# Tail of a four-layer kernel: two rounding steps on ScalarE, and the last layer's odd gate and up products in two other banks

## The chip, the cores and the metric

The kernel is one program on one core of a Trainium2 chip. The metric is the device time of one launch in microseconds (us). The engines of the core each work through their own list of instructions in order and wait for each other through semaphores: TensorE (PE, with its weight loads PEld), VectorE (DVE), ScalarE (ACT), GpSimd (POOL), and SyncE (SP), which issues most DMA transfers. TensorE writes its products into PSUM, which has eight banks of 128 partitions by 512 float32 numbers.

## The reference

x has 4 x 512 tokens of 512 channels. Each of four layers adds a feed-forward block of a conditioned copy of x. The change touches only the last two layers (L2 and L3); cut to what matters they are:

```python
z = cond_ref(x, fside, fside, w, u, cond)      # sigmoid(x) times a ratio that does not depend on x
# L2: both factors of a product are quantised; h has 2048 columns
act_quant  = lambda x: clip(round(x * s), -128, 127) / s,  s = 127 / max(|x|, per token)
h = gelu(act_quant(z) @ weight_quant(w1).T + b1)
x = x + act_quant(h) @ weight_quant(w2).T + b2
# L3: blocks of 32 columns share an exponent; each number is rounded to a tiny float
z = cond_ref(x, ...)
inter = silu(q_act(z) @ q_w(w_gate).T) * (q_act(z) @ q_w(w_up).T)      # 2048 columns
x = x + q_act(inter) @ q_w(w_down).T
```

The kernel rounds to an integer by adding the constant MAGIC = 12582912 in float32 (which drops the fraction) and subtracting it again.

## The kernel before, in words

The first three quarters of the program compute the conditioning and layers L0 and L1. The last part, the tail (`tail_sp`, `tail_dve`, `tail_act`, `tail_pool`, `tail_pe`), does L2 and L3. It works on 16 tiles of 128 tokens in a software pipeline of five stages: in pass t (from -1 to 18) stage A works on tile t+1, B on tile t, C on t-1, D on t-2, E on t-3. Passes 3 to 14 hold all five stages; passes 3 to 12 are a hardware loop of two bodies.

- A: transpose z of L2 (`z2T`) and x plus bias (`xcol`) on TensorE, evict x (L731), scale and round z (`tq` L618, `qz` L620), transpose it (L812) and evict it as `qzT` (L761).
- B: first product of L2 in four chunks of 512 columns (L831) into the two banks `bh[0]` and `bh[1]` in turn; VectorE adds the bias (`hh`, L632), ScalarE applies Gelu (L743), VectorE takes the row maximum (L624). Then rounding: ScalarE scales and adds MAGIC (L758, two halves of 1024), VectorE subtracts it and caps at 127 (`qh`, L673). TensorE transposes `qh` (L812), ScalarE evicts `qhT` (L768), and the second product follows (L887, 16 matmuls), whose result VectorE adds to x (L703).
- C: z of L3 is made (L655), its block scales (L657 to L661); POOL scales it (`mzi`, L792), VectorE converts it (`mz8`, L668), POOL scales back (`mzb`, L796), TensorE transposes it, ScalarE evicts `mzT` (L764).
- D: four chunks k of gate (L861, one bank `bg`) and up (L865, one bank `bu`) products; ScalarE applies Silu to the gate (L754), VectorE multiplies by up (`it`, L650) and takes block maxima of each half (L677); then block scales (L681 to L685) and the conversion (L687 to L700 on VectorE, L799 and L803 on POOL).
- E: transposes of `ib`, eviction (L747), the down product (L853, 16 matmuls), and the addition to x (L664).

The order on each engine is written out by hand in `body`. In stage D TensorE's gate chunk k waits until Silu of chunk k-1 has read `bg` (`s_sl3`), and up chunk k until the multiplication of chunk k-1 has read `bu` (`s_gv`). On VectorE the multiplication of chunk 0 is followed by stage C's four small steps, the addition L664, then `qh` of the first half, the multiplication of chunk 1, `qh` of the second half, the maximum L677, the multiplication of chunk 2, `mz8`, the multiplication of chunk 3. ScalarE's short ACTIVATEs on `warm` (L738, L749, L770) load the table of Gelu, Silu and Sigmoid ahead of their use.

`own_a` makes VectorE wait for its own step through the semaphore `s_ca`, `at_least` is a wait that is left out where its value is not positive. `Fori` is the hardware loop.

Of the kernel before, what the change touches and what calls it, by code (L numbers as in the profile page):

```python
# [12 lines left out]
F32 = mybir.dt.float32  # L13
# [9 lines left out]
P = 128  # L23
# [37 lines left out]
def adaln_ffn_kernel(nc, A, out):  # L61
# [245 lines left out]
    bi = [sb(f"bi{u}", [P, F // BLOCK], F32) for u in range(4)]  # L307
    magic = sb("magic", [P, 1], F32)
    warm = sb("warm", [P, 3], F32)
# [222 lines left out]
    ALLX = 4 * (NOUT + 4)  # L532
    CA, CB, CC = 4, 3, 3

# [58 lines left out]
    def tail_dve(v):  # L593
        v.wait_ge(s_x, ALLX)
        v.memset(magic[:, :], MAGIC).then_inc(s_mg, 1)

        def body(t, slot, stages):
# [13 lines left out]
            def quantise_z():  # L611

                v.wait_ge(s_t1, a + 1)
                own_a(v.tensor_reduce(sa[:, 0:1], bz_t[:, :], AX.X, ALU.max, apply_absolute_value=True))
                own_a(v.tensor_scalar(sa[:, 1:2], sa[:, 0:1], 1e-5, 1.0 / 127.0, ALU.max, ALU.mult))
                v.tensor_scalar(sa[:, 4:5], sa[:, 1:2], wmean[:, 0:1], None, ALU.mult)
                own_a(v.reciprocal(sa[:, 2:3], sa[:, 1:2]))
                own_a(v.tensor_scalar(tq[:, :], bz_t[:, :], sa[:, 2:3], MAGIC, ALU.mult, ALU.add))  # L618
                at_least(v, s_t3, a)
                v.tensor_scalar(qz[:, :], tq[:, :], MAGIC, 127.0, ALU.subtract, ALU.min).then_inc(s_qz, 1)  # L620

# [6 lines left out]
            if "B" in stages:  # L628
                for k in range(HC):
                    v.wait_ge(s_hp, HC * i + k + 1)  # L630
                    hk = hh[:, k * D:(k + 1) * D]
                    v.scalar_tensor_tensor(hk, bh[k % 2][:, :], sb2[:, 4:5], b1b[:, k * D:(k + 1) * D], ALU.mult, ALU.add).then_inc(s_hv, 1)  # L632
                    if k:
                        gelu_max(k - 1)
                    if k == 2 and "A" in stages:
                        quantise_z()
# [7 lines left out]
            for k in range(HC):  # L644
                if "D" in stages:
                    if k == 0:
                        at_least(v, s_i8, 2 * d)
                    v.wait_ge(s_sl3, HC * d + k + 1)
                    v.wait_ge(s_up, HC * d + k + 1)
                    v.tensor_tensor(it[:, k * D:(k + 1) * D], sl[k % 2][:, :], bu[:, :], ALU.mult).then_inc(s_gv, 1)  # L650
                if "C" in stages and k == 0:
# [13 lines left out]
                if "C" in stages and k == 2:  # L665
                    v.wait_ge(s_mzi, c + 1)
                    alone(v, s_passed["dve"])
                    v.tensor_scalar(mz8[:, :], mzi[:, :], 7.5 / 64, -7.5 / 64, ALU.min, ALU.max, saturate=False).then_inc(s_mz8, 1)  # L668
                if "B" in stages and k < 2:
                    part = slice(k * HH, (k + 1) * HH)  # L670
                    v.wait_ge(s_ht, 2 * i + k + 1)
                    at_least(v, s_t4, 2 * i)
                    v.tensor_scalar(qh[:, part], hh[:, part], MAGIC, 127.0, ALU.subtract, ALU.min).then_inc(s_qh, 1)  # L673
                if "D" in stages and k % 2:
# [32 lines left out]
    def tail_act(act):  # L707
# [14 lines left out]
        def body(t, slot, stages):  # L722
# [16 lines left out]
            for k in range(HC):  # L739
# [4 lines left out]
                if "E" in stages and k in (0, 2):  # L744
                    u = k // 2
                    act.wait_ge(s_t8, 2 * e + u + 1)
                    act.activation(ibT[:, u * HT:(u + 1) * HT, :].rearrange("p c t -> p (c t)"), bf(bq), ACT.Copy).then_inc(s_e8, 1)  # L747
            if "D" in stages:
                act.activation(warm[:, 1:2], magic[:, 0:1], ACT.Silu)  # L749
            for k in range(HC):  # L750
                if "D" in stages:
                    act.wait_ge(s_gp, HC * d + k + 1)
                    at_least(act, s_gv, HC * d + k - 1)
                    act.activation(sl[k % 2][:, :], bg[:, :], ACT.Silu).then_inc(s_sl3, 1)  # L754
                if "B" in stages and k < 2:
                    part = slice(k * HH, (k + 1) * HH)
                    act.wait_ge(s_hs, i + 1)
                    act.activation(hh[:, part], hh[:, part], ACT.Identity, bias=magic[:, 0:1], scale=stB[:, 12:13]).then_inc(s_ht, 1)  # L758
            if "A" in stages:
                act.wait_ge(s_t3, a + 1)  # L760
# [46 lines left out]
    def tail_pe(pe):  # L807
# [7 lines left out]
        def body(t, slot, stages):  # L815
# [8 lines left out]
            for k in range(HC):  # L824
                if "B" in stages:
                    if k == 0:
                        pe.wait_ge(s_e3, i + 1)
                        pe.wait_ge(s_wT, 16)
                    at_least(pe, s_hv, HC * i + k - 1)
                    for q in range(C):  # L830
                        mm = pe.matmul(bh[k % 2][:, :], qzT[:, q, :], w1T[:, q, k * D:(k + 1) * D], start=(q == 0), stop=(q == C - 1))  # L831
# [23 lines left out]
            if "D" in stages:  # L855
                pe.wait_ge(s_e6, d + 1)
                pe.wait_ge(s_wT, 16 * 4)
                for k in range(HC):
                    at_least(pe, s_sl3, HC * d + k)
                    for q in range(C):  # L860
                        mm = pe.matmul(bg[:, :], mzT[:, q, :], gT[:, q, k * D:(k + 1) * D], start=(q == 0), stop=(q == C - 1))  # L861
                    mm.then_inc(s_gp, 1)
                    at_least(pe, s_gv, HC * d + k)
                    for q in range(C):
                        mm = pe.matmul(bu[:, :], mzT[:, q, :], uT[:, q, k * D:(k + 1) * D], start=(q == 0), stop=(q == C - 1))  # L865
                    mm.then_inc(s_up, 1)
# [1459 lines left out]
```

## Time and profile before

| | us |
|---|---|
| median of 3 runs (lowest, highest) | 2299.79 (2296.23, 2306.43) |
| the profiled execution's own time | 2305.84 |
| its span on the core | 2304.1 |
| tail with all five stages, passes 3 to 14 (1854.86 to 2210.19) | 355.33 |
| passes 15 to 18 (2210.19 to 2304.1) | 93.91 |

The span runs from the first to the last instruction that the profiler recorded. A pass is taken from the start of TensorE's transposes of `z2T` to the same point of the next pass. The tail's passes 1 to 18 run from 1800.73 to 2304.1, so about a fifth of the span.

### The profile page before, as it was taken

To read this page: it belongs to the slowest core of one execution; us is meant where nothing else is said; L and a number is where in the kernel's file an instruction comes from. 1 tells how busy PE (TensorE), PEld (TensorE's weight loads), DVE (VectorE), ACT (ScalarE), POOL (GpSimd) and SP (SyncE) were. 2 spreads that over 40 slices of the span, in tenths; PEclk is the share of its full clock that TensorE was granted. 3 is DMA by queue.
4 is the path that set the end of the run, shared out by engine and by line. 5 is a ranking of instruction groups with operands and counts; after the bars stand their busy time and mean duration, and the time that the engine had idled before them with its cause. 6 is when DMAs were issued, how large, how long until landed. Compare 5 with 4: busy or idle time off the path is not lost.

```text
span 2304.1 us, 26631 instructions
## 1 busy us (share of the span) xinstructions
PE 1805.0 (78%) x7588; PEld 1179.1 (51%) x7588; DVE 1703.4 (74%) x2863; ACT 1108.6 (48%) x1730; POOL 623.3 (27%) x447
## 2 busy tenths in 40 slices
PE   2121999977999999996879898988876388777775
PEld 2111887764444444445767777766654233333332
DVE  7898796886889999994645476767664487888874
ACT  7787212112777777773321234343113466666652
POOL 0211221573444444444311000000000132222222
PEclk6555999988999999998989999999987799999997
DMA  5633221125998777828010131221425200000000
GB/s 171 230 124 104 82 66 46 15 36 141 264 263 240 181 192 190 245 56 283 30 34 1 51 98 58 84 86 54 121 65 127 70 19 28 27 27 27 19 10 14
DMA packets 211964, 229.10 MB, mean 99 GB/s; under 512 B 64351, under 2 KB 139758, under 8 KB 211712
## 3 DMA queue, kind: packets, MB, share of 16 engines
q1 hardware_dynamic: 191824, 193.89, 27.3%
q0 software_dynamic: 20016, 33.73, 7.5%
q8 instruction: 56, 0.92, 0.2%
q14 instruction: 68, 0.56, 0.1%
HBM read 250.82 MB, written 73.73 MB: 141 GB/s over the span
## 4 chain that ended last, share of the span: by engine, by line
PE 35%; DVE 28%; DMA 11%; issue 11%; ACT 10%; SPq 2%; POOL 2%; ACTq 0%; DVEq 0%; POOLq 0%
PE bank L2203 10%; PE bank L2094 5%; PE bank L2218 4%; PE bank L2108 2%; DMA zg<-zrow,slot_token 2%; DMA wt<-in_L_ffn_w_dram 2%; PE bank L887 2%; PE bank L865 2%; PE bank L2199 1%; PE bank L812 1%; PE bank L853 1%; DVE XT L1296 1%; DVE nf L1176 1%; DVE wv L1315 1%; PE bank L2130 1%
## 5 line engine op out<-in xcount | busy, mean ns | idle before, releaser
L2203 PE MATMUL bank<-ring_all,zTs 128*128 x640 | 291.3, 598 | 5.4 <-issue 5.1
L1998 POOL DMA_INDIRECT acc<-oe,slot_token x80 | 136.7, 1709 | 236.9 <-ACT oe L1778 229.2
L2203 PEld LDWEIGHTS bank<-ring_all,zTs 128*128 128x128 f32 x640 | 115.9, 191 | 125.9 <-issue 125.9
L2218 PE MATMUL bank<-ring_all,hTs 128*128 x320 | 151.0, 594 | 1.1 <-DVE hTs L1479 1.0
L2276 PE MATMUL bank<-W0h,Zh 128*128 128x512 f32 x256 | 106.7, 417 | 22.5 <-DVE cwb L1564 11.6
L2276 PE MATMUL bank<-W1h,Zh 128*128 128x512 f32 x256 | 104.5, 408 | 20.6 <-DVE cwb L1564 11.5
L2051 PE MATMUL bank<-ident,sg 128*128 128x128 f32 x64 | 17.7, 432 | 118.4 <-DVE sg L1255 118.4
L2276 PE MATMUL bank<-W0h,Zl 128*128 128x512 f32 x256 | 104.8, 409 | 0.0
L2276 PE MATMUL bank<-W0l,Zh 128*128 128x512 f32 x256 | 104.2, 407 | 0.0
L2276 PE MATMUL bank<-W1l,Zh 128*128 128x512 f32 x256 | 102.6, 401 | 0.0
L2276 PE MATMUL bank<-W1h,Zl 128*128 128x512 f32 x256 | 102.5, 400 | 0.0
L865 PE MATMUL bank<-uT,mzT 128*128 128x512 bf16 x256 | 74.0, 416 | 34.2 <-DVE it L650 34.1
L1991 POOL DMA_INDIRECT zg<-zrow,slot_token x80 | 90.4, 1131 | 32.6 <-issue 22.6
L1922 POOL TENSOR_TENSOR W0l<-raw,W0h 128x1024 fp32r<-128x1024 f32 x18 | 45.0, 2502 | 199.0 <-ACT W0h L1633 191.4
L1922 POOL TENSOR_TENSOR W1l<-raw,W1h 128x1024 fp32r<-128x1024 f32 x17 | 41.3, 2429 | 190.7 <-ACT W1h L1633 190.7
L650 DVE TENSOR_TENSOR it<-sl,bank 128x512 f32<-128x512 f32 x64 | 43.6, 682 | 57.8 <-PE bank L865 50.3
L2094 PE MATMUL bank<-Zh,W1h 128*128 128x512 f32 x192 | 78.1, 407 | 9.2 <-DVE prb L1367 4.6
L2094 PE MATMUL bank<-Zh,W0h 128*128 128x512 f32 x192 | 77.6, 404 | 9.6 <-DVE sg L1290 4.1
L1296 DVE TENSOR_TENSOR XT<-XT,bank 128x512 f32<-128x512 f32 x96 | 61.7, 682 | 29.0 <-PE bank L2108 28.9
L1720 ACT ACTIVATE sg<-bank 128x512 f32<-128x512 f32 x48 | 28.4, 591 | 110.6 <-PE bank L2094 81.6
L2051 PE MATMUL bank<-ident,nat 128*128 128x128 f32 x128 | 31.3, 418 | 63.1 <-DMA nat<-in_x_dram 45.8
L861 PE MATMUL bank<-gT,mzT 128*128 128x512 bf16 x256 | 73.5, 414 | 8.5 <-ACT sl L754 8.5
(404 smaller groups left out, 5247.9 us busy)
## 6 DMA issues: line engine op xcount, KB each, us to landing
ring_all<-in_L_ffn_we_dram SPq DMA_DIRECT2D x240, 512.0 KB
wt<-in_L_ffn_w_dram SPq DMA_DIRECT2D x64, 256.0 KB
ratios<-ro SPq DMA_DIRECT2D x48, 256.0 KB, 2.4
acc<-zero SPq DMA_DIRECT2D x2, 4096.0 KB, 18.6
back<-acc SPq DMA_DIRECT2D x32, 256.0 KB
r<-ratios SPq DMA_DIRECT2D x32, 256.0 KB, 3.1
raw<-in_L_ffn_ws_dram SPq DMA_DIRECT2D x24, 256.0 KB, 3.4
ek<-fek SPq DMA_DIRECT2D x18, 256.0 KB, 3.3
```

Source lines behind the costliest of these rows:

```text
L861: mm = pe.matmul(bg[:, :], mzT[:, q, :], gT[:, q, k * D:(k + 1) * D], start=(q == 0), stop=(q == C - 1))
L865: mm = pe.matmul(bu[:, :], mzT[:, q, :], uT[:, q, k * D:(k + 1) * D], start=(q == 0), stop=(q == C - 1))
L887: mm = pe.matmul(bo[:, :], qhT[:, q, :], w2T[:, q, :], start=(q == 0), stop=(q == F // P - 1))
L1296: v.tensor_tensor(xt, xt, obk[d][:, :], ALU.add).then_inc(s_x, 1)
L1922: g.tensor_tensor(W[par][1][:, rows:rows + 2, :], raw[q % 2][:, :, :], W[par][0][:, rows:rows + 2, :].bitcast(F32), ALU.subtract).then_inc ...
L1991: g.indirect_dma_start(out=zg[t % NG][:, :], out_offset=None, in_=zrow, in_offset=bass.IndirectOffsetOnAxis(ap=slot_token[:, t:t + 1], axi ...
L1998: g.indirect_dma_start(out=accs[t % 2], out_offset=bass.IndirectOffsetOnAxis(ap=slot_token[:, t:t + 1], axis=0), in_=oe[t % 3][:, :], in_o ...
L2051: mm = pe.transpose(dst[:, q * P:(q + 1) * P], src(q), ident[:, :])
L2094: last = pe.matmul(hbk[m][k][:, :], W[par][w][:, c, k * HU + m * P:k * HU + (m + 1) * P], Z[act][:, c, tt * S:(tt + 1) * S], start=(c == 0 ...
L2203: mm = pe.matmul(hbk[1][t % 2][:, :], zTs[t % 2][:, c, :], weights(c), start=(c == 0), stop=(c == C - 1))
L2218: mm = pe.matmul(obk[1 + t % 2][:, :], hTs[t % 2][:, m, :], weights(C + m), start=(m == 0), stop=(m == 1))
L2276: mm = pe.matmul(quad[i % 4][:, :], Z[act][:, c, ti * P:(ti + 1) * P], W[par][w][:, c, :], start=(c == 0 and (w, act) == PASSES[0]), stop= ...
```

## The change

It has two parts.

1. Rounding moves to ScalarE. `tq` (scale and add MAGIC) and `qz` (subtract MAGIC) of stage A are now two ACTIVATEs that follow the last Gelu and stand ahead of the Silu table load; between them ScalarE waits for its own result. `qh` is two ACTIVATEs, one after Silu of chunk 2, one after Silu of chunk 3. The cap at 127 is dropped with them. `magic` gets a second column, -MAGIC.
2. In stage D the gate products of chunks 1 and 3 go to `bh[0]` and their up products to `bh[1]`, the banks of stage B's first product. Gate and up chunk k now wait for chunk k-2's readers, and odd chunks for VectorE's last two reads of `bh` in this pass (`s_hv`). Stage B's first two chunks of the next pass wait for Silu and the multiplication of chunk 3.

```diff
     def tail_dve(v):
...
                 own_a(v.reciprocal(sa[:, 2:3], sa[:, 1:2]))
-                own_a(v.tensor_scalar(tq[:, :], bz_t[:, :], sa[:, 2:3], MAGIC, ALU.mult, ALU.add))
-                at_least(v, s_t3, a)
-                v.tensor_scalar(qz[:, :], tq[:, :], MAGIC, 127.0, ALU.subtract, ALU.min).then_inc(s_qz, 1)
...
             if "B" in stages:
                 for k in range(HC):
                     v.wait_ge(s_hp, HC * i + k + 1)
+                    if k == 0:
+                        at_least(v, s_qh, 2 * i)
...
-                    v.tensor_tensor(it[:, k * D:(k + 1) * D], sl[k % 2][:, :], bu[:, :], ALU.mult).then_inc(s_gv, 1)
+                    v.tensor_tensor(it[:, k * D:(k + 1) * D], sl[k % 2][:, :], (bu, bh[1])[k % 2][:, :], ALU.mult).then_inc(s_gv, 1)
...
-                if "B" in stages and k < 2:
-                    part = slice(k * HH, (k + 1) * HH)
-                    v.wait_ge(s_ht, 2 * i + k + 1)
-                    at_least(v, s_t4, 2 * i)
-                    v.tensor_scalar(qh[:, part], hh[:, part], MAGIC, 127.0, ALU.subtract, ALU.min).then_inc(s_qh, 1)
...
     def tail_act(act):
...
+            if "A" in stages:
+                act.wait_ge(s_ca, CA * a + 3)
+                act.activation(tq[:, :], bz_t[:, :], ACT.Identity, bias=magic[:, 0:1], scale=stA[1 - slot][:, 2:3]).then_inc(s_mg, 1)
+                act.wait_ge(s_mg, a + 2)
+                at_least(act, s_t3, a)
+                act.activation(qz[:, :], tq[:, :], ACT.Identity, bias=magic[:, 1:2]).then_inc(s_qz, 1)
             if "D" in stages:
                 act.activation(warm[:, 1:2], magic[:, 0:1], ACT.Silu)
             for k in range(HC):
                 if "D" in stages:
                     act.wait_ge(s_gp, HC * d + k + 1)
                     at_least(act, s_gv, HC * d + k - 1)
-                    act.activation(sl[k % 2][:, :], bg[:, :], ACT.Silu).then_inc(s_sl3, 1)
+                    act.activation(sl[k % 2][:, :], (bg, bh[0])[k % 2][:, :], ACT.Silu).then_inc(s_sl3, 1)
...
+                if "B" in stages and k >= 2:
+                    part = slice((k - 2) * HH, (k - 1) * HH)
+                    act.wait_ge(s_ht, 2 * i + k - 1)
+                    at_least(act, s_t4, 2 * i)
+                    act.activation(qh[:, part], hh[:, part], ACT.Identity, bias=magic[:, 1:2]).then_inc(s_qh, 1)
...
     def tail_pe(pe):
...
                     at_least(pe, s_hv, HC * i + k - 1)
+                    if "E" in stages and k < 2:
+                        at_least(pe, (s_sl3, s_gv)[k], HC * e + 4)
...
                 for k in range(HC):
-                    at_least(pe, s_sl3, HC * d + k)
+                    at_least(pe, s_sl3, HC * d + k - 1)
+                    if "B" in stages and k % 2:
+                        at_least(pe, s_hv, HC * i + 3)
                     for q in range(C):
-                        mm = pe.matmul(bg[:, :], mzT[:, q, :], gT[:, q, k * D:(k + 1) * D], start=(q == 0), stop=(q == C - 1))
+                        mm = pe.matmul((bg, bh[0])[k % 2][:, :], mzT[:, q, :], gT[:, q, k * D:(k + 1) * D], start=(q == 0), stop=(q == C - 1))
                     mm.then_inc(s_gp, 1)
-                    at_least(pe, s_gv, HC * d + k)
+                    at_least(pe, s_gv, HC * d + k - 1)
+                    if "B" in stages and k % 2:
+                        at_least(pe, s_hv, HC * i + 4)
                     for q in range(C):
-                        mm = pe.matmul(bu[:, :], mzT[:, q, :], uT[:, q, k * D:(k + 1) * D], start=(q == 0), stop=(q == C - 1))
+                        mm = pe.matmul((bu, bh[1])[k % 2][:, :], mzT[:, q, :], uT[:, q, k * D:(k + 1) * D], start=(q == 0), stop=(q == C - 1))
                     mm.then_inc(s_up, 1)
```

The order of instructions changes on two engines; TensorE's rows stay in their order and only their waits change. The first place is ScalarE in a pass with all stages, from the last Gelu (`hh<-hh`) to the eviction of `qzT`. Before:

```order
L743 ACTIVATE hh<-hh 128x512
L749 ACT_TABLE_LOAD
L749 ACTIVATE warm<-magic 128x1
L754 ACTIVATE sl_274<-bank 128x512
L758 ACTIVATE hh<-hh,magic,stB 128x1024
L754 ACTIVATE sl_275<-bank 128x512
L758 ACTIVATE hh<-hh,magic,stB 128x1024
L754 ACTIVATE sl_274<-bank 128x512
L754 ACTIVATE sl_275<-bank 128x512
L761 ACTIVATE qzT<-bank 128x512
```

The same place after the change (lines have moved: Gelu is L739, Silu L756, the first rounding step of `hh` L760, `qzT` L768):

```order
L739 ACTIVATE hh<-hh 128x512
L746 ACTIVATE tq<-bank,magic,stA_265 128x512
L749 ACTIVATE qz<-tq,magic 128x512
L751 ACT_TABLE_LOAD
L751 ACTIVATE warm<-magic 128x1
L756 ACTIVATE sl_274<-bank 128x512
L760 ACTIVATE hh<-hh,magic,stB 128x1024
L756 ACTIVATE sl_275<-bank 128x512
L760 ACTIVATE hh<-hh,magic,stB 128x1024
L756 ACTIVATE sl_274<-bank 128x512
L765 ACTIVATE qh<-hh,magic 128x1024
L756 ACTIVATE sl_275<-bank 128x512
```

Two ACTIVATEs have come between the last Gelu and the Silu table load, and `qh` of the two halves behind the third and the fourth Silu. The second `qh` and then the eviction of `qzT` follow the last row shown.

The second place is VectorE in the same pass, from the addition of stage E to the fourth multiplication. Before:

```order
L664 TENSOR_TENSOR XT<-bank,XT 128x4x128
L673 TENSOR_SCALAR qh<-hh 128x1024
L650 TENSOR_TENSOR it<-sl_275,bank 128x512
L673 TENSOR_SCALAR qh<-hh 128x1024
L677 TENSOR_REDUCE bi_284<-it 128x32
L650 TENSOR_TENSOR it<-sl_274,bank 128x512
L668 TENSOR_SCALAR mz_270<-mzi 128x512
L650 TENSOR_TENSOR it<-sl_275,bank 128x512
```

After the change (the multiplication is L651, the maximum L673, `mz8` L669):

```order
L665 TENSOR_TENSOR XT<-bank,XT 128x4x128
L651 TENSOR_TENSOR it<-sl_275,bank 128x512
L673 TENSOR_REDUCE bi_284<-it 128x32
L651 TENSOR_TENSOR it<-sl_274,bank 128x512
L669 TENSOR_SCALAR mz_270<-mzi 128x512
L651 TENSOR_TENSOR it<-sl_275,bank 128x512
```

The two `qh` steps are gone, and the maximum now stands directly behind the multiplication whose result it reads.

## Rows read from the trace of the kernel before

**Rows 1.** The page, part 1: busy time of each engine, share, instructions.
```profile
PE 1805.0 (78%) x7588; PEld 1179.1 (51%) x7588; DVE 1703.4 (74%) x2863; ACT 1108.6 (48%) x1730; POOL 623.3 (27%) x447
```

**Rows 2.** Windows, one pass each: length, busy PE, PEld, DVE, ACT, POOL, granted clock, DMA.
```profile
1854.86:1883.54 28.68, 22.49 (x134) 10.92 (x133) 24.40 (x42) 19.02 (x29) 8.18 (x5) 1.00 0.10 29
...
1942.93:1974.17 31.24, 25.27 (x133) 11.84 (x132) 24.10 (x42) 19.03 (x29) 8.18 (x5) 0.89 0.09 25
...
2002.85:2032.53 29.68, 23.75 (x134) 11.41 (x133) 24.37 (x42) 18.91 (x29) 8.18 (x5) 0.94 0.09 27
2032.53:2061.19 28.66, 22.52 (x134) 10.90 (x132) 24.38 (x42) 19.03 (x29) 8.17 (x5) 1.00 0.10 27
...
2180.53:2210.19 29.66, 23.71 (x133) 11.37 (x132) 24.38 (x42) 17.34 (x24) 6.96 (x4) 0.94 0.06 19
```

**Rows 3.** Timeline of PE, pass 9: start, us, work, idle before and its releaser.
```profile
2051.56 1.04 PE L865 MATMUL bank<-uT,mzT 128*128 128x512 bf16 x4 [2.33 <-DVE it L650]
...
2055.48 0.40 PE L812 MATMUL bank<-identb,mzb 128*128 128x128 bf16 x4 [0.33 <-POOL mzb L796]
...
2057.74 3.61 PE L887 MATMUL bank<-w2T,qhT 128*128 128x512 bf16 x16 [0.48 <-ACT qhT L768]
2061.19 0.60 PE L812 MATMUL bank<-ident,z2T 128*128 128x128 f32 x4
```

**Rows 4.** Timeline of DVE, pass 9.
```profile
2041.88 0.75 DVE L618 TENSOR_SCALAR tq<-bank,stA 128x512 f32<-128x512 f32 x1
2042.66 0.43 DVE L620 TENSOR_SCALAR qz<-tq 128x512 bf16<-128x512 f32 x1
2043.00 0.74 DVE L632 SCALAR_TENSOR_TENSOR hh<-bank,stA,b1b 128x512 f32<-128x512 f32 x1
...
2049.64 1.27 DVE L673 TENSOR_SCALAR qh<-hh 128x1024 bf16<-128x1024 f32 x1
2050.83 0.67 DVE L650 TENSOR_TENSOR it<-sl,bank 128x512 f32<-128x512 f32 x1
2051.43 0.68 DVE L673 TENSOR_SCALAR qh<-hh 128x1024 bf16<-128x1024 f32 x1
2052.03 1.21 DVE L677 TENSOR_REDUCE bi<-it 128x32 f32<-128x1024 f32 x1
...
2053.76 0.41 DVE L668 TENSOR_SCALAR mz<-mzi 128x512 fp8e4<-128x512 f32 x1
2055.03 0.69 DVE L650 TENSOR_TENSOR it<-sl,bank 128x512 f32<-128x512 f32 x1 [0.86 <-PE bank L865]
...
2061.78 1.23 DVE L700 TENSOR_TENSOR ib<-i,bi 128x1024 bf16<-128x1024 fp8e4 x1 [0.18 <-DVE i L695]
```

**Rows 5.** Timeline of ACT, pass 9.
```profile
2043.78 0.63 ACT L743 ACTIVATE hh<-hh 128x512 f32<-128x512 f32 x1 [2.24 <-DVE hh L632]
2044.43 1.28 ACT L749 ACT_TABLE_LOAD   x1
...
2045.83 0.58 ACT L754 ACTIVATE sl<-bank 128x512 f32<-128x512 f32 x1
2046.31 1.23 ACT L758 ACTIVATE hh<-hh,magic,stB 128x1024 f32<-128x1024 f32 x1
```

**Rows 6.** Timeline of POOL, pass 9.
```profile
2049.32 1.05 POOL L792 TENSOR_TENSOR mzi<-z,bz 128x512 f32<-128x512 f32 x1 [11.03 <-DVE bz L661]
...
2054.38 1.05 POOL L796 TENSOR_TENSOR mzb<-mz,bz 128x512 bf16<-128x512 fp8e4 x1 [4.01 <-DVE mz L668]
```

**Rows 7.** Timeline of PE, passes 0, 1 and 8: the start of pass 1, and slow products.
```profile
1779.89 5.27 PE L887 MATMUL bank<-w2T,qhT 128*128 128x512 bf16 x16 [0.35 <-ACT qhT L768]
1800.73 1.11 PE L812 MATMUL bank<-ident,z2T 128*128 128x128 f32 x4 [15.57 <-POOL z2T L781]
1823.12 4.15 PE L887 MATMUL bank<-w2T,qhT 128*128 128x512 bf16 x16 [0.27 <-ACT qhT L768]
...
2021.81 1.53 PE L865 MATMUL bank<-uT,mzT 128*128 128x512 bf16 x4 [2.25 <-DVE it L650]
```

More of the change, by code:

```diff
@@ L307, in adaln_ffn_kernel @@
     bi = [sb(f"bi{u}", [P, F // BLOCK], F32) for u in range(4)]
-    magic = sb("magic", [P, 1], F32)
+    magic = sb("magic", [P, 2], F32)
     warm = sb("warm", [P, 3], F32)
@@ L532, in adaln_ffn_kernel @@
     ALLX = 4 * (NOUT + 4)
-    CA, CB, CC = 4, 3, 3
+    CA, CB, CC = 3, 3, 3
     def passes(engine, body):
@@ L594, in tail_dve @@
         v.wait_ge(s_x, ALLX)
-        v.memset(magic[:, :], MAGIC).then_inc(s_mg, 1)
+        v.memset(magic[:, 1:2], -MAGIC)
+        v.memset(magic[:, 0:1], MAGIC).then_inc(s_mg, 1)
         def body(t, slot, stages):
@@ L613, in quantise_z @@
                 v.wait_ge(s_t1, a + 1)
+                at_least(v, s_qz, a - 1)
                 own_a(v.tensor_reduce(sa[:, 0:1], bz_t[:, :], AX.X, ALU.max, apply_absolute_value=True))
```

## The prediction
> **What bounds the kernel now.** I read the page's busy times first [rows 1]: no engine is full over the span (TensorE 78%, VectorE 74%), so the question is which waits follow each other where the change is made. Then I cut the tail into passes, from one start of the `z2T` transposes to the next, and asked for the windows [rows 2]: twelve passes with all five stages run from 1854.86 to 2210.19, 355.33 us or 29.61 each. Of the twelve, four have a granted clock of 1.00 and take 28.66 to 28.68; six have 0.94 and take about 29.7; two have 0.89 and take about 31.2. In a pass of 28.66 TensorE is busy 22.52, VectorE 24.38, ScalarE 19.03 and POOL 8.17. So nothing is full here either, VectorE is nearest, and a chain through several engines sets the pass.
>
> Third, the timelines of pass 9 (2032.53 to 2061.19, full clock), read backwards from its end. The next pass begins when the second product of L2 is through: it starts at 2057.74 and the `z2T` transposes follow 3.45 later [rows 3]. It waits for `qhT`, ScalarE's eviction, which stands behind the eviction of `mzT`, which needs the transpose of `mzb` at 2055.48 [rows 3]; from that transpose to the product are 2.26. The transpose waits for POOL's `mzb` (2054.38, 1.05 long) [rows 6], that for VectorE's `mz8` at 2053.76 [rows 4], and `mz8` waited for nothing but VectorE's own list. In this list stand, from 2049.64 on, `qh`, a multiplication, `qh`, the maximum and a multiplication, without a pause [rows 4]. Further back, VectorE's first multiplication waits for Silu of chunk 0 (2045.83), that for the table load (2044.43) and the last Gelu (2043.78), which had waited 2.24 for VectorE's bias addition [rows 5]; the addition came right behind `tq` and `qz` [rows 4]. TensorE itself stands still for 2.33 before the up product of chunk 2, because the one bank for up is not read yet [rows 3], but it makes up for it: VectorE's fourth multiplication waits only 0.86 for its product [rows 4].
>
> **The change part by part.** *`tq` and `qz`.* VectorE loses the time from 2041.88 to 2043.00, 1.12 us [rows 4]. The bias addition and the last Gelu come 1.12 earlier, the Gelu at 2042.66. Behind it ScalarE now does both steps before the table load. No row shows them there; the nearest is Silu, 512 columns from PSUM in 0.58 [rows 5], and I take 0.58 and 0.60, with 0.1 for the wait on its own result. The load begins at 2042.66 + 0.63 + 1.28 = 2044.57 instead of 2044.43: 0.14 late. At best it is 0.1 early; at worst, if the addition is held by something else and does not come earlier, 1.26 late.
>
> *`qh`.* On VectorE the first half takes 1.19 of the list (2049.64 to 2050.83), the second 0.60 (2051.43 to 2052.03) [rows 4]. The maximum then stands right behind the multiplication it reads and must wait for its end: 0.67 + 0.04 instead of the 0.60 after which an unrelated step may start, 0.11 lost. So `mz8` comes 1.19 + 0.60 - 0.11 = 1.68 earlier, less 0.14 from above: 1.54. The first `qh` was 1.27 long and the second 0.68 for the same shape; the first ran beside POOL's `mzi` (2049.32 to 2050.37) [rows 4, 6].
>
> The Trainium skill (SBUF — State Buffer, on the two separate sides) says that VectorE in its two-port modes and GpSimd take a shared port pair as an exclusive lock. The trace agrees so far: 1.27 beside POOL, 0.68 without. By that rule the multiplication that now starts beside `mzi` is free, as it has one input in PSUM; were it held until POOL's end, each pass would lose some 0.6 and the time would be about 2279.
>
> On ScalarE the two `qh` are priced by the rounding step of the same size, 1.23 [rows 5]. From Silu of chunk 0 at 2045.97 on it has four Silus at about 0.5 and four steps of 1.23, so it is through at 2052.9, and with `qzT` (0.6) at 2053.5. The `mzb` transpose now comes at 2055.48 - 1.54 = 2053.94. So the 2.5 us are hidden behind VectorE and POOL, with 0.4 to spare; if each ran twice as long, `mzT` would be 2 us late. Silu of chunk 3 ends near 2051.8, before VectorE wants it at 2052.6.
>
> *Two banks more.* The up product of chunk 2 now waits for the first multiplication (2046.5) and does not stall; that of chunk 3 waits for the second, which ends near 2050.5, when TensorE arrives there. So the fourth multiplication is taken up right behind `mz8`, at 2052.6 instead of 2055.03, and the block scaling of `it` with `ib` (2061.78) comes 2.4 earlier [rows 4]. The next pass starts only 1.5 earlier, so this branch has more room than before. The waits on `s_hv` are met some 3 us before the odd chunks come, and those for the next pass's first chunks some 7 us before. VectorE's two new waits are as early: `qh` is finished at 2052.9, and behind that wait stands the next tile's first bias addition, in the next pass; the one on `s_qz` is for a tile before. No transfer and no step of POOL changes its place; SP's loads and stores wait for results that only come sooner. Extra waits in TensorE's list I cost at nothing; behind the waiting matmuls stand only transposes that wait longer for `mzb`.
>
> *The sum of a pass.* 28.66 - 1.54 = 27.1 at full clock. The clock is the unknown. Today it adds 29.61 - 28.66 = 0.95 per pass. A slow stretch begins just after the stall before the up product: in pass 8 four matmuls took 1.53 instead of 1.04 behind an idle time of 2.25 [rows 3, 7]. This stall goes, but TensorE finishes stage D at about 2051.5 and waits 2.4 for `mzb`, then has only short transposes before the second product. A fall of the clock would now hit that product, which is on the chain: 5.27 instead of 3.61, 1.66 more [rows 3, 7]. Bounds per pass are 0 and 1.66; I take 0.7, between today's 0.95 and none, since TensorE stands still less in all. A pass: 27.8; twelve passes: 12 x (29.61 - 27.8) = 21.7.
>
> The other passes: pass 1 starts at 1800.73 after TensorE has waited 15.57 for a transfer-bound `z2T` [rows 7], so what passes -1 and 0 gain or lose is absorbed (there `qh` on ScalarE makes pass 0 some 2 us longer). Passes 1, 2 and 15 hold stages B and C and should gain about 1.5 each, 16 and 17 have only the better banks, an estimate of 0.8 each: 6 together, with bounds 0 and 9.
>
> Sum: 21.7 + 6 = 28 off the profiled execution (2305.84, span 2304.1). That execution is 6 above the median 2299.79; the passes should be the same in both, so I take 28 off the median: 2272.
>
> **The rivals.** (1) *The low clock moves onto the second product in every pass.* For it: it now comes after the longest quiet stretch of TensorE, and the product took 5.27 and 4.15 in passes 0 and 1 [rows 7]. Against it: in pass 9 it kept full clock behind 2.3 us of short transposes and waits [rows 3]. Price 1.66: a pass of 28.8, 12 x 0.8 + 6 = 16 off, 2284. The Trainium skill (TensorE: Matmul & The Clock Gate, on psum-queue depth-cycling) describes products that go round PSUM banks with small pauses between groups and a clock that falls and rises again; the change goes round more banks, and by that rule the time would be this rival's.
>
> (2) *Full clock in all passes.* The stall behind which the slow stretches began is gone. A pass of 27.1, 30 + 8 = 38 off, 2262.
>
> (3) *ScalarE becomes the bound.* `tq` and `qz` come where VectorE's saving doesn't arrive, or `qh` holds up `mzT`. Against it: 0.4 us to spare and the 2.24 idle before the last Gelu [rows 5]. Price 1.1 per pass and for the others too, about 16: 2288, hardly to be told from no change.
>
> (4) *Slower.* The clock falls during the wait for `mzb` and stays low through the second product and into the next pass. Its place is the second product (3.45 at full clock, 6.9 at half) and two chunks of the next (0.86 each more): 5.2 per pass, a pass of 32.3, 12 x 2.7 - 6 = 26 more: 2326. It decides from 2.5 per pass on, the 29.61 - 27.1 that the chain gives. Against it: no pass of the twelve lost more than 31.23 - 28.66 = 2.6 to the clock [rows 2].
>
> **How the numbers follow.** Forecast 0.60, (1) 0.18, (2) 0.13, (3) 0.06, (4) 0.03. A difference of 0.5% (11.5 us) is what a measurement of this kernel can tell from no change. Faster by more: forecast, (1) and (2), 0.91; within: (3), 0.06; slower: (4), 0.03. The range runs from just under (2) to just over (1), 2259 to 2286.
>
> **What would show it.** In the changed profile: the idle time of TensorE before the up product, 2.33, is gone, and there is one of 2 to 2.5 before the `mzb` transpose. On VectorE `mz8` begins 2.3 to 2.6 us after the second multiplication's place in the list, where today it is 4.1 (2053.76 - 2049.64) [rows 4]. The Silu table load begins within 0.2 of its old distance from the pass's start (11.9). Passes at clock 1.00 take 27.0 to 27.3. The prediction is wrong if these passes take over 28, if ScalarE's `qh` run over 1.3, or if the second product takes over 5 in most passes.

## The result, and the profile after

The changed kernel took 2278.36 us, the median of four runs (2275.14 to 2280.90), against 2302.61 before: a ratio of 0.9897, 95% interval 0.9868 to 0.9925. On another chip, six runs of it against the kernel before gave 0.9896 (0.9874 to 0.9919). It is faster by 1%, and 6 us slower than the forecast of 2272. The profiled execution took 2277.54 (span 2275.8), 28.3 less than the profiled one before.

The forecast's sum was 28, so it came out as forecast, but its parts did not. Cut in the same way at the starts of the `z2T` transposes:

| stretch | before | after | difference | forecast |
|---|---|---|---|---|
| up to the start of pass 1 | 1800.73 | 1793.49 | -7.2 | 0 |
| passes 1, 2 | 54.13 | 51.31 | -2.8 | -3.0 |
| passes 3 to 14 | 355.33 | 346.15 | -9.2 | -21.7 |
| passes 15 to 18 | 93.91 | 84.85 | -9.1 | -3.1 |

The first row belongs to no part of the change: the tail begins some 5 us earlier in this execution, and pass 1 waits for its transfer all the same. In the profiles of the twelve runs below pass 1 starts anywhere between 1793.70 and 1801.40, with no order by kernel, so a row of this size comes from execution to execution. From pass 1 on the two profiles differ by 21.1. What is to be explained is the third row, and the fourth. Of the twelve full passes none has the granted clock 1.00. Up to pass 12 they alternate between 0.94 and 0.89, as these two do (windows of the changed kernel: the stretch, its length, then busy time of PE, PEld, DVE, ACT, POOL, the granted clock and the DMA):

```profile
1989.34:2019.25 29.91, 24.91 (x133) 12.05 (x132) 22.25 (x39) 22.30 (x33) 8.18 (x5) 0.89 0.09 26
2019.25:2047.40 28.15, 23.27 (x133) 11.91 (x132) 21.19 (x38) 22.14 (x33) 8.18 (x5) 0.94 0.10 28
```

VectorE has lost 2 to 3 us of work per pass and ScalarE has 3 more [rows 2]. Over the whole span they are busy 1657.6 and 1161.0, against [rows 1] (the page of the changed kernel, part 1):

```profile
PE 1802.7 (79%) x7588; PEld 1186.3 (52%) x7588; DVE 1657.6 (73%) x2800; ACT 1161.0 (51%) x1794; POOL 628.6 (28%) x447
```

The timeline of PE in these two passes (start, us, work, idle before it and its releaser), which answers to [rows 3]:

```profile
1996.37 0.62 PE L819 MATMUL bank<-identb,ib 128*128 128x128 bf16 x8 [1.95 <-ACT ibT L743]
1996.83 1.81 PE L840 MATMUL bank<-w1T,qzT 128*128 128x512 bf16 x4
1998.43 4.56 PE L862 MATMUL bank<-dT,ibT 128*128 128x512 bf16 x16
...
2012.18 0.40 PE L819 MATMUL bank<-identb,mzb 128*128 128x128 bf16 x4 [2.06 <-POOL mzb L803]
...
2014.27 5.14 PE L900 MATMUL bank<-w2T,qhT 128*128 128x512 bf16 x16 [0.31 <-ACT qhT L775]
...
2037.47 1.04 PE L878 MATMUL bank<-uT,mzT 128*128 128x512 bf16 x4 [0.22 <-DVE it L651]
...
2040.91 0.40 PE L819 MATMUL bank<-identb,mzb 128*128 128x128 bf16 x4 [2.17 <-POOL mzb L803]
2041.14 1.96 PE L819 MATMUL bank<-identb,qh 128*128 128x128 bf16 x16
2043.25 4.32 PE L900 MATMUL bank<-w2T,qhT 128*128 128x512 bf16 x16 [0.16 <-ACT qhT L775]
2047.40 0.60 PE L819 MATMUL bank<-ident,z2T 128*128 128x128 f32 x4
```

The stall of 2.33 before an up product is gone; before the `mzb` transpose there are now 2.06 and 2.17 of idle time where there was 0.33. Behind it the second product of L2, which the next pass waits for, takes 5.14 and 4.32 in place of 3.61 [rows 3]. In every other pass the down product is slow too, behind a wait of 1.95 for `ibT`. The granted clock in short windows through the second product of the first of these passes shows its level: half of full speed, then full speed.

```profile
2014.27:2015.50 1.23, 1.23 (x3) 0.40 (x4) 1.06 (x2) 1.21 (x2) 1.23 (x1) 0.50 0.00 0
2015.50:2016.50 1.00, 1.00 (x4) 0.43 (x3) 1.00 (x1) 0.99 (x2) 1.00 (x1) 0.50 0.00 0
...
2017.50:2018.50 1.00, 1.00 (x6) 0.49 (x5) 0.97 (x1) 0.00 (x0) 0.00 (x0) 1.00 0.00 0
```

VectorE in the second of these two full passes, against [rows 4]:

```profile
2028.68 0.75 DVE L633 SCALAR_TENSOR_TENSOR hh<-bank,stA,b1b 128x512 f32<-128x512 f32 x1
...
2036.74 0.68 DVE L651 TENSOR_TENSOR it<-sl,bank 128x512 f32<-128x512 f32 x1
2037.45 1.22 DVE L673 TENSOR_REDUCE bi<-it 128x32 f32<-128x1024 f32 x1
...
2039.18 0.42 DVE L669 TENSOR_SCALAR mz<-mzi 128x512 fp8e4<-128x512 f32 x1
```

and ScalarE in the same pass, against [rows 5]:

```profile
2030.00 0.76 ACT L746 ACTIVATE tq<-bank,magic,stA 128x512 f32<-128x512 f32 x1
2030.80 0.72 ACT L749 ACTIVATE qz<-tq,magic 128x512 bf16<-128x512 f32 x1
2031.54 1.28 ACT L751 ACT_TABLE_LOAD   x1
...
2036.63 1.15 ACT L765 ACTIVATE qh<-hh,magic 128x1024 bf16<-128x1024 f32 x1
```

From the pass's start at 2019.25 the bias addition comes after 9.43 (10.47 before), the table load after 12.29 (11.90), `mz8` after 19.93 (21.23). The lists moved as the forecast said; TensorE's clock took most of it back.

### The profile page after: what moved, and what is told of

It is laid out like the page before. It is cut to its first block, busy times and chain, and to the rows that moved or that the text cites. A ratio compares the mean times of both kernels' runs of the same rounds, so it can differ in the third digit from the quotient of the medians.

```text
span 2275.8 us, 26727 instructions
## 1 busy us (share of the span) xinstructions
PE 1802.7 (79%) x7588; PEld 1186.3 (52%) x7588; DVE 1657.6 (73%) x2800; ACT 1161.0 (51%) x1794; POOL 628.6 (28%) x447
## 4 chain that ended last, share of the span: by engine, by line
PE 32%; DVE 27%; DMA 12%; issue 11%; ACT 11%; POOL 4%; SPq 2%; ACTq 0%; POOLq 0%; DVEq 0%
PE bank L2216 9%; PE bank L2107 5%; PE bank L2231 4%; DMA zg<-zrow,slot_token 3%; PE bank L900 3%; DMA wt<-in_L_ffn_w_dram 2%; PE bank L862 2%; POOL slots L1973 2%; PE bank L2121 2%; DMA acc<-oe,slot_token 1%; PE bank L819 1%; DVE XT L1309 1%; PE bank L2212 1%; DVE nf L1189 1%; DVE wv L1328 1%
## 5 line engine op out<-in xcount | busy, mean ns | idle before, releaser
L1733 ACT ACTIVATE sg<-bank 128x512 f32<-128x512 f32 x48 | 28.3, 591 | 112.1 <-PE bank L2107 80.5
L651 DVE TENSOR_TENSOR it<-sl,bank 128x512 f32<-128x512 f32 x64 | 43.5, 679 | 55.4 <-PE bank L878 40.8
L1309 DVE TENSOR_TENSOR XT<-XT,bank 128x512 f32<-128x512 f32 x96 | 61.4, 681 | 28.3 <-PE bank L2121 28.1
L633 DVE SCALAR_TENSOR_TENSOR hh<-bank,stA,b1b 128x512 f32<-128x512 f32 x64 | 47.9, 748 | 40.5 <-PE bank L840 38.9
L2064 PEld LDWEIGHTS bank<-ident,sg 128*128 128x128 f32 x64 | 11.7, 218 | 124.2 <-DVE sg L1268 124.2
```

Source lines behind the costliest of these rows:

```text
L1309: v.tensor_tensor(xt, xt, obk[d][:, :], ALU.add).then_inc(s_x, 1)
L2064: mm = pe.transpose(dst[:, q * P:(q + 1) * P], src(q), ident[:, :])
```

## Experiments

My theory after the first look: the rounding takes 1.3 us out of the chain of a pass, and TensorE's quiet stretch, now in front of the `mzb` transpose, puts the low clock on the second product. The rival: the new banks add a wait that shows only in the chain. Pass means below are of the eleven passes 3 to 13 of the profiled execution, from one start of the `z2T` transposes to the next; in this measure the kernel before has 29.61 and the changed one 28.99. Ratios are to the kernel before on the same chip, five rounds each, with their 95% intervals.

### The two parts apart

`rounding_only` is the changed kernel with the one bank for gate and one for up of the kernel before:

```
-  mm = pe.matmul((bu, bh[1])[k % 2][:, :], mzT[:, q, :], ...
+  mm = pe.matmul(bu[:, :], mzT[:, q, :], ...
-  at_least(pe, s_gv, HC * d + k - 1)    # and the waits on s_hv, E's two waits
+  at_least(pe, s_gv, HC * d + k)        # the same for gate: bg, s_sl3
```

> The changed kernel with its first part alone: tq, qz and qh on ScalarE, but gate and up products in one bank each, with the waits of before. The list theory (the shorter list of VectorE ahead of mz8 is what shortens a pass, the banks are not on that chain): a pass at full clock takes 27.3 to 27.6, against 28.66 before and some 27.4 by the chain of the changed kernel; TensorE still stands before the up product of chunk 2, about 1.1 instead of 2.33, and for less time before the mzb transpose. Twelve passes 333 to 346, the kernel 2267 to 2283. The rival (TensorE's stalls for a free bank are what counts): no gain without the banks, 2295 to 2305.

`banks_only` is the kernel before with only these bank edits.

> The kernel before with the second part alone: odd gate and up chunks in the two banks of L2's first product, all rounding on VectorE as before. The list theory: mz8 stays where it was, so a pass at full clock stays at 28.6 to 28.7; only passes 16 and 17 gain about 1 each, and the clock may move a little: 2290 to 2306. The rival (the stall of 2.33 before the up product is worth its length): 12 x 2.3 less, 2270 to 2280.

Measured: 0.9864 (0.9839 to 0.9889) for the rounding alone, 1.0007 (0.999 to 1.0024) for the banks alone. The rounding carries the whole gain; its ratio alone is below the 0.9897 of both together, though the intervals overlap. The windows of two passes of `rounding_only`:

```profile
1967.76:1995.46 27.70, 22.14 (x132) 10.99 (x132) 21.63 (x38) 22.26 (x33) 8.17 (x5) 1.00 0.10 28
1995.46:2024.34 28.88, 23.60 (x131) 11.42 (x133) 21.64 (x38) 22.38 (x33) 8.17 (x5) 0.94 0.10 27
```

and of `banks_only`:

```profile
2007.60:2038.63 31.03, 24.52 (x130) 12.21 (x132) 23.90 (x41) 19.06 (x29) 8.14 (x5) 0.89 0.09 25
2038.63:2069.05 30.42, 24.05 (x132) 12.38 (x133) 25.07 (x42) 18.82 (x29) 8.26 (x6) 0.89 0.09 26
```

Eight of the eleven passes of `rounding_only` have clock 1.00 and take 27.70, a little over what I expected; the mean is 28.02. In `banks_only` none has 1.00 and the mean is 30.70; I had expected 28.6 to 28.7 at full clock and only a small move of the clock. Its time stays that of the kernel before because what the eleven passes lose, about 12, is mostly won back from pass 14 on (115.92 against 123.57). PE in a pass of each, `rounding_only` first:

```profile
1989.47 0.40 PE L819 MATMUL bank<-identb,mzb 128*128 128x128 bf16 x4 [0.33 <-POOL mzb L803]
1990.19 1.10 PE L819 MATMUL bank<-identb,qh 128*128 128x128 bf16 x16 [0.33 <-ACT qzT L768]
1992.01 3.61 PE L894 MATMUL bank<-w2T,qhT 128*128 128x512 bf16 x16 [0.72 <-ACT qhT L775]
```

```profile
2061.59 0.61 PE L812 MATMUL bank<-identb,mzb 128*128 128x128 bf16 x4 [2.65 <-POOL mzb L796]
2061.99 2.00 PE L812 MATMUL bank<-identb,qh 128*128 128x128 bf16 x16
2064.25 4.96 PE L893 MATMUL bank<-w2T,qhT 128*128 128x512 bf16 x16 [0.27 <-ACT qhT L768]
```

With one bank TensorE's last products come late, it idles 0.33 before the `mzb` transpose and the product behind takes 3.61. With two banks it is early, idles 2.65, and the same product takes 4.96. These two kernels differ in the rounding too, but each pair that differs in the banks alone shows the same: 0.33 and 3.61 in `rounding_only` against 2.17 and 4.32 in the changed kernel, and 0.33 and 3.61 in the kernel before [rows 3] against 2.65 and 4.96 here. So the banks move a quiet stretch to where a low clock costs most.

### Filling the wait

If the low clock is the cost, work for TensorE in that wait should bring it back without touching the chain. `fill_mzb` puts eight products of 512 columns into the bank `bo`, which nobody reads at that time, in front of the `mzb` transpose:

```
+  if "B" in stages and "E" in stages:
+      pe.wait_ge(s_yo, e + 1)
+      for _ in range(8):
+          pe.matmul(bo[:, :], w1T[:, 0, 0:P], w1T[:, 0, 0:D], start=True, stop=True)
   pe.wait_ge(s_mz, c + 1)
```

> The changed kernel, and in the passes with stages B and E TensorE makes 8 products of 128x512 into the bank bo, which nobody reads, while it waits for mzb (idle 2.1 to 2.3 there). They are 8 x 0.216 = 1.7 us at full clock, and only fill the wait. The clock theory (the low clock in the second product of L2 comes from this idle stretch and costs 0.8 to 1.5 a pass): the product takes 3.6 instead of 4.3 to 5.1, passes 27.4 where nothing else falls, twelve passes 330 to 340, the kernel 2262 to 2272. The rival (the clock falls anyway, or the pass is long for another reason): 2275 or more, since extra products can only delay.

`fill_both` has seven more before the second `ib` transposes:

```
+  if "B" in stages:
+      pe.wait_ge(s_x2, min(t, NT) if isinstance(t, int) else t)
+      for _ in range(7):
+          pe.matmul(bo[:, :], w1T[:, 0, 0:P], w1T[:, 0, 0:D], start=True, stop=True)
   pe.wait_ge(s_ibg, e + 1)
```

> As fill_mzb, and 7 more such products into bo in the other wait of a pass, before the second transposes of ib (idle 1.9, behind which every second pass shows a slow down product). The clock theory: all twelve passes at a granted clock of 1.00 and 27.3 to 27.5 us, together 328 to 331, the kernel 2256 to 2263, without any instruction of the computation changed. The rival (pass lengths of 28.2 and 29.9 have a cause other than the clock, such as ScalarE's list or VectorE's): 2275 or more.

Measured: 0.9816 (0.9792 to 0.984) and 0.9804 (0.9779 to 0.9828). In both all eleven passes have clock 1.00 and the mean is 27.21. Two windows of `fill_mzb`:

```profile
1957.43:1984.64 27.21, 23.49 (x140) 11.91 (x141) 21.60 (x38) 21.95 (x33) 8.19 (x5) 1.00 0.11 29
1984.64:2011.85 27.21, 23.28 (x139) 11.90 (x141) 21.59 (x38) 21.93 (x33) 8.18 (x5) 1.00 0.10 29
```

and its PE at the place in question:

```profile
1979.10 0.40 PE L819 MATMUL bank<-identb,mzb 128*128 128x128 bf16 x4 [0.45 <-POOL mzb L803]
1979.33 0.61 PE L819 MATMUL bank<-identb,qh 128*128 128x128 bf16 x8
1980.27 0.61 PE L819 MATMUL bank<-identb,qh 128*128 128x128 bf16 x8 [0.33 <-ACT mzT L771]
1981.19 3.61 PE L904 MATMUL bank<-w2T,qhT 128*128 128x512 bf16 x16 [0.31 <-ACT qhT L775]
```

Work that computes nothing takes 1.78 us off each pass (28.99 to 27.21). This shows that the clock, not a wait of the new banks, costs the difference: the rival falls. The second filling found nothing left to win in these passes, so it told no more than the first: the wait for `ibT`, 1.87 to 2.04, still stood in all eleven passes of `fill_mzb`, and their clock was 1.00.

A row also gives what the banks are worth once the clock is full: 27.70 with one bank, 27.21 with two. The 0.49 lies behind the `mzb` transpose: from it to the product are 2.54 with one bank (1989.47 to 1992.01) and 2.09 with two (1979.10 to 1981.19). With one bank Silu of chunk 3 waits 1.41 for its gate product, `qh` and `qzT` come late behind it, and the `qh` transposes wait for `qzT`. That is the prediction's rival (3) in part: with one bank `qh` on ScalarE does hold up the chain.

### Is it the filling alone?

The same work in the kernel before could give the same. `before_fill` has eight such products in the stall before the up product of chunk 2; `banks_fill` is `banks_only` with eleven before the `mzb` transpose.

```
+  if k == 2 and "B" in stages and "E" in stages:
+      pe.wait_ge(s_yo, e + 1)
+      for _ in range(8):
+          pe.matmul(bo[:, :], w1T[:, 0, 0:P], w1T[:, 0, 0:D], start=True, stop=True)
   at_least(pe, s_gv, HC * d + k)
```

> The kernel before, with 8 products of 128x512 into bo, which nobody reads, in TensorE's stall of 2.33 before the up product of chunk 2. The clock theory (today's 0.95 per pass over the 28.66 comes from this stall): the up and gate products behind it stay at full clock, passes with a clock of 0.94 and 0.89 become rare or vanish, the mean over passes 3 to 13 goes from 29.6 to 28.7 to 29.0, the kernel 6 to 11 less than before. The rival (the other wait of 1.95, before the second ib transposes, is as guilty): the mean stays above 29.2.

> The second part alone (odd chunks in the banks of L2's first product, all rounding on VectorE), with 11 products of 128x512 into bo in the wait for mzb, 2.65 long in the run of the second part alone. It takes the clock out of the comparison. The list theory (a second bank pair does not shorten the chain, which runs through VectorE's list to mz8): all passes at clock 1.00 and 28.5 to 28.7, as the full-clock passes of before. The rival (the banks do shorten the pass and the low clock alone hid it): 27.5 or less. The kernel 2275 to 2290 by the first.

Measured: 0.9951 (0.9936 to 0.9967), passes 28.92 in the mean; and 0.993 (0.9913 to 0.9947), passes 28.88. Both stay far from 27.21: filling gives clock back, and only the rounding shortens the chain by more than 0.2. One window of `banks_fill` below full clock, one at full clock:

```profile
1934.53:1964.51 29.98, 25.94 (x145) 12.63 (x144) 24.30 (x42) 18.95 (x29) 8.18 (x5) 0.94 0.09 26
1964.51:1993.00 28.49, 24.24 (x145) 12.19 (x143) 24.38 (x42) 18.69 (x29) 8.18 (x5) 1.00 0.10 28
```

At full clock the banks shorten the old chain by 28.67 - 28.49 = 0.18. In neither kernel do all passes have 1.00, as I had expected of `banks_fill`: two of the eleven of `before_fill` have 0.94, and three of `banks_fill`. PE in such a pass of `before_fill`:

```profile
1941.82 1.00 PE L812 MATMUL bank<-identb,ib 128*128 128x128 bf16 x8 [1.95 <-ACT ibT L747]
1942.62 1.91 PE L831 MATMUL bank<-w1T,qzT 128*128 128x512 bf16 x4
1944.33 4.10 PE L853 MATMUL bank<-dT,ibT 128*128 128x512 bf16 x16
```

The wait of 1.95 for `ibT` is a second place where the clock can fall; the other nine passes have a wait of 1.87 to 2.04 there and kept 1.00. That called for the filling there to be tried again where some passes are slow.

### Which rounding is worth moving

`tq` and `qz` on ScalarE delay the table load by 0.39, more than I forecast. `qh_banks` leaves these two on VectorE, moves `qh` alone, and keeps the banks; `qh_banks_fill` has the eight products too.

```
-  CA, CB, CC = 3, 3, 3
+  CA, CB, CC = 4, 3, 3
+  own_a(v.tensor_scalar(tq[:, :], bz_t[:, :], sa[:, 2:3], MAGIC, ALU.mult, ALU.add))
+  v.tensor_scalar(qz[:, :], tq[:, :], MAGIC, 127.0, ALU.subtract, ALU.min).then_inc(s_qz, 1)
-  act.activation(tq[:, :], bz_t[:, :], ACT.Identity, bias=magic[:, 0:1], scale=...)
-  act.activation(qz[:, :], tq[:, :], ACT.Identity, bias=magic[:, 1:2]).then_inc(s_qz, 1)
```

> The changed kernel with tq and qz back on VectorE in their old place: only qh on ScalarE, and the two banks. The list theory: mz8 comes 1.68 earlier than before as in the changed kernel, but the Silu table load is not 0.39 late, so the chain at full clock is 27.0 (changed kernel: 27.2 with the wait filled). With the low clock of the changed kernel, 1.3 to 1.8 a pass: mean 28.3 to 28.8, the kernel within 5 of the changed one, rather below. The rival (VectorE's 1.12 for tq and qz is part of the gain): mean 29.5 or more, 2290.

> qh_banks with the 8 products of fill_mzb in the wait for mzb. The clock and list theories together: every pass at clock 1.00 and 26.9 to 27.1, against 27.21 in fill_mzb, the kernel 1 to 4 below fill_mzb, 2258 to 2265. The rival (tq and qz on VectorE lengthen the list as much as they did before): 28.0 or more per pass, 2270 and above.

Measured: 0.989 (0.9872 to 0.9907), passes 28.65; and 0.9825 (0.9808 to 0.9842), passes 27.25. Windows of `qh_banks_fill`:

```profile
1988.00:2014.82 26.82, 23.43 (x141) 11.90 (x140) 22.67 (x40) 20.54 (x31) 8.18 (x5) 1.00 0.10 29
...
2041.64:2070.02 28.38, 25.11 (x141) 12.43 (x140) 22.66 (x40) 20.91 (x31) 8.18 (x5) 0.94 0.10 28
```

At full clock a pass takes 26.82, 0.39 less than with all three on ScalarE, which is the 0.39 by which the load was late. With `qh` on ScalarE and the banks in place, moving `tq` and `qz` as well is thus a loss. Three of the eleven passes were at 0.94, where I had expected 1.00 in all, each with a slow down product behind the wait for `ibT`, so the mean (27.25) hides the gain. The one pass of `qh_banks` that kept 1.00 without any filling took 26.81: the filling changes nothing in the chain but the clock.

### The last runs

All on one chip: the changed kernel again, the rounding alone again, and two kernels with every wait filled. `qh_banks_fill_both` is `qh_banks_fill` with the seven products before the second `ib` transposes; `fill_all` has products in the waits of the last passes too:

```
+  if "B" not in stages and (k or t > 16):
+      pe.wait_ge(s_x2, NT)
+      pe.wait_ge(s_yo, e)
+      for _ in range(6 if k else {17: 22, 18: 30}[t]):
+          pe.matmul(bo[:, :], w1T[:, 0, 0:P], w1T[:, 0, 0:D], start=True, stop=True)
```

> The changed kernel once more, on one chip with the run of its first part alone. In the profiles a pass took 28.99 with the banks and 28.02 without them, and what follows pass 13 took 112 with and 119 without. If both hold in the timed runs, the two kernels differ by 11 - 7 = 4 or less, the changed one the slower: 0.987 to 0.991 of before. If the clock's share differs from execution to execution, no difference.

> The first part alone once more, beside the changed kernel on one chip: 0.985 to 0.989 of before, 2 to 6 below the changed kernel, if the banks' loss to the clock in passes 3 to 14 is larger than their gain in the last passes; equal or above it if not.

> qh_banks_fill with 7 more products into bo in the wait before the second ib transposes, where three of its passes still lost 1.57 to a slow down product. The clock theory: all passes at clock 1.00 and 26.8, together 295 for passes 3 to 13, the kernel 4 to 6 below qh_banks_fill, 0.979 to 0.981 of before. The rival (the slow down product has another cause): some passes of 28.4 remain.

> qh_banks_fill_both and, in the last three passes, which have no stage B, 22 and 30 products into bo in the long waits before the first ib transposes of passes 17 and 18, and 6 before the second ones. The clock theory: the down products of passes 17 and 18 go from about 5.0 to 3.6, the end is 2 to 4 shorter, 0.977 to 0.980 of before. The rival (the products delay the transposes or the clock stays low): no gain or 1 to 3 more.

| kernel | median us | ratio to before (95%) | mean pass |
|---|---|---|---|
| before | 2305.28 | | 29.61 (first profile) |
| changed | 2281.31 | 0.9896 (0.9874 to 0.9919) | 28.97 |
| rounding alone | 2273.31 | 0.9868 (0.9847 to 0.9888) | 27.80 |
| `qh_banks_fill_both` | 2258.01 | 0.9793 (0.9771 to 0.9814) | 26.82 |
| `fill_all` | 2256.13 | 0.9787 (0.9766 to 0.9808) | 26.83 |

The median of the changed kernel lies 8 us above that of the rounding alone. The two intervals overlap, but five of the six runs of the rounding alone (2270.79 to 2274.29) lie below five of the six of the changed kernel (2277.14 to 2283.82), and the earlier ratios, 0.9864 and 0.9897, stand in the same order. From pass 1 on their profiles differ by 5.0: with the banks the passes 3 to 13 take 12.8 more, passes 1 and 2 and those from 14 on 7.8 less. `qh_banks_fill_both` has all passes at 1.00, and its median lies 23 us under the changed kernel's. `fill_all` won only 2 more, within the noise. Its profile shows the effect all the same, 108.16 from pass 14 on against 112.58, but pass 1 started 4.7 later in it than in the other. The down products of the last passes, which take 4.90 and 5.11 in the changed kernel,

```profile
2243.50 4.90 PE L862 MATMUL bank<-dT,ibT 128*128 128x512 bf16 x16
...
2266.99 5.11 PE L862 MATMUL bank<-dT,ibT 128*128 128x512 bf16 x16
```

take 3.62 each in `fill_all`:

```profile
2226.42 3.62 PE L867 MATMUL bank<-dT,ibT 128*128 128x512 bf16 x15
...
2248.24 3.62 PE L867 MATMUL bank<-dT,ibT 128*128 128x512 bf16 x15
```

## Why the prediction was right, and where not

*The time.* Right in sign and within its range, 6 us too low. That 28 was forecast and 28.3 came between the two profiled executions is luck: 7.2 of it lie before pass 1, where no term of the sum stands, and from pass 1 on it is 21.1. Of the terms a large one was too favourable (21.7, measured 9.2) and another too small (3.1, measured 9.1).

*The signs.* The idle time before the up product went and one of 2.06 to 2.18 before the `mzb` transpose came, as said. The table load was not within 0.2 of its old place. No full pass had clock 1.00, so the 27.0 to 27.3 show only where the wait is filled (27.21). The second product took over 5 in five of the twelve passes, which is not most, but it was slow in eleven.

*`tq`, `qz`.* Forecast: the addition 1.12 earlier, the load 0.14 late. Measured: 1.04 earlier, and 0.39 late, mostly since the two steps take 0.76 and 0.72 where I had taken 0.58 and 0.60 from Silu's row. `qh_banks_fill` shows the 0.39 as a loss of the whole pass.

*`qh`.* Forecast `mz8` 1.54 earlier; it came 1.30 earlier, the missing 0.24 being the load's. From the second multiplication to `mz8` are 2.44 (2036.74 to 2039.18), inside the 2.3 to 2.6. ScalarE's `qh` took 1.15 and, with the banks, held up nothing. The multiplication that now starts beside POOL's `mzi` was not held up: it took 0.68, with `mzi` from 2036.42 to 2037.47 (POOL of the changed kernel):

```profile
2036.42 1.05 POOL L799 TENSOR_TENSOR mzi<-z,bz 128x512 f32<-128x512 f32 x1 [13.72 <-DVE bz L662]
```

The Trainium skill (SBUF — State Buffer, on the two separate sides) takes into its lock VectorE's two-port modes and its instructions with two inputs in SBUF; this one has only one there. The trace agrees, with 0.68 here against the 1.27 of `qh` [rows 4].

*The banks.* I gave them nothing in the chain. That was near for VectorE's rounding (0.18) and short for ScalarE's (0.49): the sum of a pass at full clock, 27.1, was met at 27.21 only because the banks' 0.49 is in it. The rounding without them gives 27.70, and with `qh` alone and the banks 26.82.

*The clock: the step that failed.* I took 0.7 per pass, "since TensorE stands still less in all", and gave rival (1), the low clock on the second product in every pass, 0.18. TensorE did wait less in all, 5.0 and 4.8 in the two passes shown in place of the 6.0 of pass 9, but where it waits decided. The clock cost 28.85 - 27.21 = 1.64 per pass in the mean of the twelve. Rival (1)'s mechanism is thus the one that came, in eleven of the twelve passes. Pass 9, which I held against that rival, was no like case: where the product kept full clock, the idle time before the `mzb` transpose was 0.33 [rows 3], not the 2.4 that I forecast myself. Passes 0 and 1 [rows 7], with 5.27 and 4.15, were the nearer rows; in pass 1 TensorE had idled 7.83 before the `mzb` transpose. That the mean agrees with rival (1)'s price, 1.66, is chance: the cost alternates, 0.94 and about 2.7, since in every other pass the down product is slow as well, which rival (1) did not have. Twelve passes gave 9.2 in place of 21.7.

The Trainium skill (TensorE: Matmul & The Clock Gate, on psum-queue depth-cycling) describes just such a clock that falls and rises again around small pauses between groups of products. The trace agrees about the pauses: clocks of 0.89 and 0.94 in turn where the change goes round more banks, and with the same banks 1.00 throughout once the pause is filled. It is the pause that counts here, not the number of banks: the kernel before has fewer in use in stage D and eight of its twelve passes below 1.00 [rows 2].

*The last passes.* They gave 9.1 where I had put 3.1, which made up half of the miss. Up to the first `ib` transposes of pass 16 it is 3.9, then 2.9 and 1.8, and 0.4 at the end. In passes 15 and 16 of the kernel before the first `ib` transposes wait 0.84 and 1.87 for VectorE's `ib`. In the changed kernel and in `banks_only`, whose fourth multiplication is early, they do not wait there, but in `rounding_only` they wait 0.57 and 1.88. So the banks bring `ib` earlier, as forecast, and in these passes TensorE waits for it. Part of the rest is clock: in pass 16 the down product went from 5.30 to 3.62, and in pass 17 from 6.19 to 4.90. In the stretch from pass 14 on, `rounding_only` has 118.57, `banks_only` 115.92, the changed kernel 112.08, before 123.57, so here the banks do bring something, and both parts count. The second profiles repeat it, 117.20 for the rounding alone and 112.07 for the changed kernel, but the fillings ahead move it: `fill_mzb` has 114.52 in the same stretch, and `banks_fill` 118.88.

*The start.* The 7.2 before pass 1 were not tested by an edit. The kernel before plus a filling that acts only behind pass 2 (`before_fill`) starts pass 1 at 1793.92, so no part of the change is needed for them. The medians differ by 24.3, nearer to the 21.1 from pass 1 on.

## What to carry to other kernels

A wait that goes in one place can come back in another: find where TensorE will stand still afterwards, and which product comes next there, before counting the gain; if that product is on the chain, price it at the low clock. If a quiet stretch can't be avoided, products into a bank that nobody reads cost nothing there as long as they fit into the wait, and kept the clock here: 1.8 us of a pass of 29. Test the parts of a change apart: two parts that both looked helpful gave no more than one of them (0.9896 against 0.9868 on one chip), and the pair beat it only with the wait filled. The rounding alone with a filling was not run; its passes at clock 1.00 took 27.70, the pair's 27.21.

## What was not expected of the hardware

Behind waits of TensorE of 1.95 to 2.65 us, each between stretches of full work, the granted clock fell below 1.00 in many passes and products ran slow, a part of them at 1.2 GHz instead of 2.4 (clock 0.50 from 2014.27 to 2016.50 of the changed kernel, 1.00 from 2017.50): 16 products of 512 columns took 4.1 to 5.3 in place of 3.61. Not every such wait does it: passes 3, 7, 9 and 13 of the kernel before have waits of 1.87 to 2.40 and clock 1.00. What decides between them no run here shows. With the `mzb` wait filled, 0.45 or less left of it, the product behind it took 3.61 in every pass. ScalarE's Identity with its scale and bias read per partition took 0.76 for 512 columns from PSUM, where Silu of this shape took 0.58 [rows 5]. Its wait for its own last result cost 0.04 (2030.76 to 2030.80).
